# Splitting layers 0's and 2's transposed features on GpSimd

### What is the reference?

```python
# first network, for l in 0, 1
m_left, m_right = h @ W_left[l].T, h @ W_right[l].T          # projections
u_left, u_right = (h @ m_left.T) / temper, (h @ m_right.T) / temper
u = u_left * adj_tri + u_left * diag_mask + u_right * swap(adj_tri)
attention = exp(u) * adj / (sum(exp(u) * adj) + 1e-10)
ctx = attention @ (h @ W_lin[l].T + b_lin[l])
h = relu(layer_norm(ctx, ln_a[l], ln_b[l]))
# second network, for each of its layers
u = (h @ h.T) / sqrt(D)
delta = softmax(u) * adj
attn = delta / (sum(delta) + 1e-10)
ctx = (attn * upper) @ hl + diag(attn) * hs + (attn * lower) @ hr   # hl, hs, hr = h @ w.T + b
h = relu(layer_norm(ctx, ln_w, ln_b))
# around each network
x = layernorm(x + network(x, adj))
```

### What was edited?

The subtractions work minus high of the turns of layers 0 and 2 (three chunks, 64 turns in the run) are issued on GpSimd, at the same place in the order of stages, instead of on VectorE. Their waits and the semaphore that they raise are the same. The splits of the input's turn and of layer 1's stay on VectorE.

```diff
@@ VectorE, turn
                 elif plain(l):
                     dve.wait_ge(turn_hi, i * TURN_HI_N + TURN_HI_AT[item] + 1)
                     vec.tensor_tensor(lo, turn_ps[:, 0:KC * S], hi, ALU.subtract).then_inc(turn_free, 1)
-                else:
-                    for c in range(KC):
-                        at = slice(c * S, (c + 1) * S)
-                        dve.wait_ge(chunk_hi_done, KC * (i * 4 + 2 * (l // 2) + s) + c + 1)
-                        last = vec.tensor_tensor(lo[:, at], work[s][:, at], hi[:, at], ALU.subtract)
-                    last.then_inc(turn_free, 1)
@@ VectorE, pair
-                    elif stage == TURN:
+                    elif stage == TURN and plain(l):
                         turn(now, item)
@@ GpSimd, pair
+                    if stage == TURN and not plain(l):
+                        hi = hT[s][:, 0, :, :].rearrange("p k r -> p (k r)")
+                        lo = hT[s][:, 1, :, :].rearrange("p k r -> p (k r)")
+                        for c in range(KC):
+                            at = slice(c * S, (c + 1) * S)
+                            pool.wait_ge(chunk_hi_done, KC * (now * 4 + 2 * (l // 2) + s) + c + 1)
+                            last = gp.tensor_tensor(lo[:, at], work[s][:, at], hi[:, at], ALU.subtract)
+                        last.then_inc(turn_free, 1)
```

### What did one profiled run look like?

The page is one execution under the profiler, slowest core; times in us unless marked ns, Lnnn a source line. Parts: engine busy times, 40 slices in busy tenths (PEclk is TensorE's granted clock), DMA queues, the critical chain, the costliest instruction groups (busy, mean ns, idle before and its releaser), DMA issues.

```text
span 2141.1 us, 36493 instructions
## 1 busy us (share of the span) xinstructions
PE 2090.4 (98%) x13632; PEld 2057.1 (96%) x13632; DVE 1505.6 (70%) x4207; ACT 852.4 (40%) x1797; POOL 379.2 (18%) x592
## 2 busy tenths in 40 slices
PE   7999999999999999999999999999999999999997
PEld 7999999999999999999999999999999999999997
DVE  7767677776777767677676776767767676676776
ACT  5443433434433344333433434343343433434333
POOL 0121111211121111121211212111121211212112
PEclk9999999999999999999999999999999999999998
DMA  6110010100101001010100101001010010100000
GB/s 204 42 45 23 23 45 16 53 16 23 45 16 53 16 26 42 16 53 23 31 31 15 60 16 38 23 16 60 16 45 23 23 45 16 45 23 23 30 1 15
DMA packets 57148, 73.54 MB, mean 34 GB/s; under 512 B 3840, under 2 KB 54288, under 8 KB 56976
## 3 DMA queue, kind: packets, MB, share of 16 engines
q1 hardware_dynamic: 53392, 58.63, 8.8%
q0 software_dynamic: 3584, 12.58, 1.6%
HBM read 58.62 MB, written 12.58 MB: 33 GB/s over the span
## 4 chain that ended last, share of the span: by engine, by line
PE 90%; DVE 6%; issue 2%; ACT 1%; DMA 0%; POOL 0%; SPq 0%; DVEq 0%; ACTq 0%
PE gemm_ps L361 69%; PE ctx_ps L361 16%; PE turn_ps L461 3%; PE turn_ps L447 2%; DVE small L776 1%; DVE proj L681 1%; DVE arena L827 1%; DVE arena L813 1%; DVE val L681 1%; DVE arena L838 1%; DVE small L780 0%; DVE x_mid L801 0%; DVE scores L725 0%; DMA x_mid<-w_dram 0%; DVE scores L732 0%
## 5 line engine op out<-in xcount | busy, mean ns | idle before, releaser
L361 PE MATMUL gemm_ps<-w_hi,hT 128*128 128x384 f32 x3072 | 874.3, 339 | 0.1
L361 PEld LDWEIGHTS gemm_ps<-w_hi,hT 128*128 128x128 f32 x3072 | 563.0, 188 | 0.3 <-DVE w_lo L672 0.3
L361 PE MATMUL gemm_ps<-w_lo,hT 128*128 128x384 f32 x1536 | 516.4, 336 | 0.0
L361 PE MATMUL gemm_ps<-hT,w_hi 128*128 128x256 f32 x2304 | 415.4, 282 | 11.7 <-DVE hT L690 11.6
L361 PEld LDWEIGHTS gemm_ps<-hT,w_hi 128*128 128x128 f32 x2304 | 361.0, 189 | 12.3 <-issue 10.5
L548 ACT CAST proj<-gemm_ps 128x512 fp32r<-128x512 f32 (+1 forms) x320 | 175.1, 547 | 422.3 <-PE gemm_ps L361 422.3
L996 POOL TENSOR_TENSOR small<-small,exps 128x2 f32<-128x2 f32 x192 | 150.7, 785 | 1057.9 <-DVE small L795 456.4
L361 PE MATMUL gemm_ps<-hT,w_lo 128*128 128x256 f32 x1152 | 324.4, 282 | 0.0
L361 PEld LDWEIGHTS gemm_ps<-w_lo,hT 128*128 128x128 f32 x1536 | 288.9, 188 | 0.0
L361 PE MATMUL ctx_ps<-val,probsT 128*128 128x386 f32 x1344 | 280.8, 340 | 1.3 <-issue 0.7
L681 DVE TENSOR_TENSOR proj<-gemm_ps,proj 128x512 fp32r<-128x512 f32 (+1 forms) x320 | 201.0, 632 | 76.3 <-ACT proj L548 76.3
(11 more groups left out here) (97 smaller groups left out, 2542.4 us busy)
## 6 DMA issues: line engine op xcount, KB each, us to landing
xT_in<-xT_dram SPq DMA_DIRECT2D x32, 384.0 KB, 3.2
x_in<-x_dram SPq DMA_DIRECT2D x32, 384.0 KB, 3.1
out_dram<-arena POOLq DMA_DIRECT2D x32, 384.0 KB, 2.9
adj<-adj_dram SPq DMA_DIRECT2D x32, 256.0 KB, 2.7
adjT<-adjT_dram SPq DMA_DIRECT2D x32, 256.0 KB, 3.1
sym<-adjT_dram SPq DMA_DIRECT2D x32, 256.0 KB, 3.7
x_mid<-w_dram SPq DMA_DIRECT2D x28, 192.0 KB, 2.4
arena<-w_dram SPq DMA_DIRECT2D x8, 192.0 KB, 3.7
```

Source lines behind the costliest of these rows:

```text
L361: ins = nc.tensor.matmul(out, st, mv, start=(done == 0), stop=(done == len(first + last) - 1))
```

### How fast was the old version?

| | before |
|---|---|
| median time | 2142.45 us |
| profiled execution | 2142.8 us, span 2141.1 us |
| mean granted TensorE clock | 0.997 |
| TensorE busy | 2090.4 us (98%) |
| VectorE busy | 1505.6 us (70%) |
| ScalarE busy | 852.4 us (40%) |
| GpSimd busy | 379.2 us (18%) |

### Faster or slower?

The kernel now needs 1.4% more time.

The changed kernel takes 2173.14 us (median of four runs, 2172.57 to 2173.23) against 2142.54 before: 30.6 us more, a ratio of 1.0143 with a 95% interval of 1.0125 to 1.016. That lies inside the predicted range, 8 us above the predicted 2165. The profiled execution's span is 2171.5 us.

What follows compares the result with a forecast made beforehand. The prediction took TensorE to bound the kernel, busy for 2090 of 2141 us. It added 32 x 0.74 = 24 us for layer 0's turns and nothing for layer 2's to 2142.5, forecasting 2165 us, range 2152 to 2180.

Steps and rivals of the forecast that it cites:

- TensorE sets the time, and relieving VectorE buys nothing: Whole kernel: TensorE busy 2090 of 2141 us; taking 192 operations, about 80 us, off VectorE shortens neither of TensorE's waits.
- There is 0.1 us to spare after layer 0's turns: After layer 0's turns: VectorE's last subtraction ends at 968.16 us, layer 1's projection weights load at 968.27.
- GpSimd needs 0.77 us for a chunk, by interpolation: Moved subtractions: 256 columns estimated at 0.77 us on GpSimd against 0.42 on VectorE, three running back to back.
- 0.74 us lost at each of 32 turns, 24 us: Layer 0's turns, two in each of 16 pairs: projection's weight load at 969.01 instead of 968.27, 24 us in all.
- the 0.03 of the prediction: After GpSimd's last subtraction at layer 0's turns: 0.03 us for the signal before TensorE's weight load.
- After layer 2's turns several value products stand between the turn and its first use ... so that nothing is added there: After layer 2's turns: value products taking 2 us or more precede the first use, so nothing is added.
- The sum: Whole kernel: 2142.5 us before plus 24 us from layer 0's turns is 2166, taken as 2165.
- Nothing gives the time back: Around the turns ScalarE and VectorE idle, and later waits shift with TensorE, so none of the 24 us is recovered.

### Why was the prediction right in direction and range, and where a step failed?

The main cause of the 30.6 us is that GpSimd, which takes 0.74 us for a chunk where VectorE takes 0.42, delivers the last low chunk about 0.7 us later, in three places of each pair where TensorE had gone on within about 0.1 us of its arrival: after layer 0's two turns, whose results the next projection reads, and after layer 2's first turn, where the next write into the buffer turn_ps waits for the same semaphore, turn_free. What is left of the delay behind the wait is 0.61 to 0.63 us in 46 of these 48 places, and 30.6 us over all of them. With GpSimd used for layer 0's turns alone the kernel took 19.7 us more; for layer 2's alone, 9.4 us more; with only the first chunk of each turn on GpSimd, nothing more (2142.38 us).

- **TensorE sets the time, and relieving VectorE buys nothing.** Right. TensorE's waits for VectorE's x_mid and projections were 12.1 and 10.5 us before and 12.1 and 10.3 after, and moving just the first chunk off VectorE left the time at a ratio of 0.9999. The 80 us of busy time that VectorE was to lose were 49, in part because some of its other operations took longer beside GpSimd; that cost no time that shows.
- **There is 0.1 us to spare after layer 0's turns.** Right. The weight load that stood 0.18 us behind the one ahead of it stands 0.86 us behind it in the changed kernel, waiting for GpSimd.
- **GpSimd needs 0.77 us for a chunk, by interpolation.** Close: 745 ns on the mean. The three do run back to back, 2.18 us together. The Trainium skill's page "GPSIMD Engine Reference", section 3.1, tells of a two-input operation on GpSimd taking 1.96 times VectorE's time for 2048 fp32 columns; at 256 columns this trace has 0.745 against 0.42 us, 1.8 times.
- **0.74 us lost at each of 32 turns, 24 us.** Mechanism right, term too large: the run with layer 0 alone lost 19.7 us, 0.62 us a turn. The three subtractions took 2.18 us together where 3 x 0.77 = 2.31 was assumed. The signal to TensorE took 0.07 us (982.73 to 982.80); the 0.03 of the prediction came from no row. And TensorE catches up 0.07 us after the wait: the step in weight loads grew by 0.68 us, but the following loads were late by 0.61.
- **"After layer 2's turns several value products stand between the turn and its first use ... so that nothing is added there."** This step failed. It looked for the first reader of hT, the operand made from the turn, and overlooked the next writer of turn_ps, the buffer that holds the turned result. The transposes of the masked probabilities come two value products after layer 2's first turn and wait for turn_free, which says both that the low halves are ready and that turn_ps is free. With GpSimd for layer 2's turns alone the kernel lost 9.4 us; when turn_ps was instead released by the relu that reads it, with all subtractions still on GpSimd, 10.1 of the 30.6 us came back (2163.09 us). In the trace before, that place had 0.1 us to spare as well: VectorE ended at 1034.54, the transposes' weights loaded at 1034.65. For layer 2's second turn, with three products before the transposes, the step holds, and nothing was added.
- **The sum.** 24 us forecast, 30.6 measured. The missed wait (9.4) and the oversized term (24 instead of 19.7) partly cancel, so the total came out better than its parts. That is luck, and so in part is the range: its bounds stood for a GpSimd chunk of 0.65 or 0.9 us, while the chunk was sized well, and what it took in was a wait that it had not been drawn for.
- **Nothing gives the time back.** Right for the changed kernel, apart from the 0.07 us caught up behind each wait: the delays that are left in the 48 places add up to 30.6 us, as much as the time grew.

The two halves measured alone, 19.7 and 9.4 us, make 29.1 of the 30.6. The delays in their places add up to 20.7 and 9.8 us, so some 1.4 us seem to be caught up elsewhere in these two kernels; where is open, and differences of this size lie within the intervals.

### What carries over to other kernels?

Ask of a moved operation when its result is wanted, not how busy the engine is that it leaves. Here VectorE at 70% beside TensorE at 98% had nothing to give, and a result with 0.1 us to spare, 0.7 us late, passed 0.6 us of it on. Follow every waiter of the semaphore that the moved operation raises. A semaphore that means both "data ready" and "buffer free" makes writers of the buffer wait too, and releasing the buffer by its true last reader took away a third of the loss here. If such work is to be shared, give the slower engine the first chunk, so that it is through before the faster one starts: with GpSimd on the first chunk alone the kernel took 2142.38 us, and with GpSimd on the first two and VectorE on the third 2152.67. Even so the sharing gained nothing here.

### What did the runs show of the hardware?

Unexpected was how much GpSimd and VectorE get in each other's way. With GpSimd on the first two chunks of a turn and VectorE on the third, VectorE's subtraction of 128x256, with both operands in SBUF, took 0.76 us (median), since it nearly always started while a like one ran on GpSimd. With GpSimd on the first chunk alone, where it had just ended, it took 0.42. The mask multiplication of 128x512 took 0.92 instead of 0.69 us in the changed kernel beside GpSimd, while the VectorE multiplication of 128x256 that reads one operand from PSUM and also ran beside GpSimd there (981.17 to 981.59 us) kept its 0.42 us, as it did in every other place (423 to 426 ns). GpSimd's own subtractions, which had started first in the stretches shown, took 0.73 to 0.75 us each there.

The clearest case is a VectorE operation on two columns, which takes 0.16 us (median) and took 0.59 to 0.70 in the 16 of 64 places where it started while GpSimd subtracted. From the changed kernel:

```profile
L764 DVE SCALAR_TENSOR_TENSOR small<-small x64: 160/161/700, 90.6 to 2150.8; 128x2 f32<-128x2 f32 x64
```

One of these places:

```profile
1064.04 0.74 POOL L1007 TENSOR_TENSOR hT<-arena,hT 128x256 fp32r<-128x256 f32 x1 [3.67 <-ACT hT L576]
...
1064.20 0.59 DVE L764 SCALAR_TENSOR_TENSOR small<-small 128x2 f32<-128x2 f32 x1
```

It ends at 1064.79, 0.01 us after GpSimd's subtraction. An operation that takes 0.16 us alone and ends with GpSimd's in this way looks held up until GpSimd is through, and not slowed. The other way round, GpSimd's subtraction took 1.12 us instead of 0.74 where a VectorE subtraction of 128x384 with both operands in SBUF had started 0.03 us before it.

The Trainium skill, "SBUF — State Buffer", section "SBUF: two separate sides", says that the two engines share a pair of ports which is held as an exclusive lock for a whole instruction, also by a VectorE operation with two SBUF inputs against a GpSimd operation that reads SBUF, and that the later one blocks. In the kernel with the third chunk on VectorE, the subtraction that started at 972.03 would by that rule wait for GpSimd's end at 972.50 and then do its work; it ended at 972.78, which agrees with the order, though the 0.28 us left after GpSimd's end are less than the full 0.42. The same 0.14 us are missing for the mask multiplication, which had 0.55 us left after GpSimd's end at 982.73 where it takes 0.69. One reading is that a fixed part of the instruction passes during the wait; no run here tests it.
